# Pairwise field products: the stores move from SyncE's queue to GpSimd's, and VectorE's first tile is peeled off its loop

### What is the reference?

```python
N_DIM, EMB = 32, 64
PAIRS = np.array(list(itertools.combinations(range(N_DIM), 2)))   # 496 pairs
xi, xj = x[:, PAIRS[:, 0]], x[:, PAIRS[:, 1]]                     # x: (2048, 32, 64) float32
out = jnp.einsum('bpe,pfe->bpf', xi, W) * xj                      # W: (496, 64, 64), out: (2048, 496, 64)
```

### Which lines change?

The loop of stores stands in GpSimd's program, after the two instructions that build the identity matrix, with the same waits and the same slices; SyncE keeps the loads of W and of the first x tile, and the last wait for all stores. The credits are gone. VectorE's first tile stands in front of its loop with the waits on stores of an earlier tile left out, its loop runs from the odd tile to the next even one, and its last tile stands behind the loop.

```diff
--- before.py
+++ after.py
@@ -70,9 +70,6 @@
               {0: [(2, False)], 1: [(3, False)], 2: [(4, False), (5, False)], 3: [(0, True)], 4: [(1, True)]}]
 
 
-CREDITS = [c for waits in PLACE_FREE[0].values() for c, same in waits if not same]
-
-
 FLIPS = {21: 0, 25: 1, 29: 2, 33: 3}
 
 
@@ -131,19 +128,9 @@
                 a, b = w_start(couples[0]) * E, w_end(couples[-1]) * E
                 sp.dma_start(w_sb[:, a:b], w[a * P:b * P].rearrange("(p n) -> p n", p=P)).then_inc(w_in[c], 16)
 
-            def tile(t, turn, odd):
-                for c, couples in enumerate(STORES):
-                    a, b = first_pair(2 * couples[0]), first_pair(2 * couples[-1] + 2)
-                    at = PLACE[odd][c]
-
-                    sp.wait_ge(drained, SLOTS + t * NSTEP + STORE_END[c] + 1)
-                    sp.dma_start(out_rows[bass.ds(t * P, P), a * E:b * E],
-                                 staging[:, at * E:(at + b - a) * E]).then_inc(stored[odd][c], 16)
-
-            each_tile(sp, tile)
             for odd in range(2):
                 for c in range(len(STORES)):
-                    sp.wait_ge(stored[odd][c], 16 * (TILES // 2 + (odd and c in CREDITS)))
+                    sp.wait_ge(stored[odd][c], 16 * (TILES // 2))
 
         @block.gpsimd
         def _(pool):
@@ -151,6 +138,17 @@
             pool.wait_ge(ones_set, 1)
             nc.gpsimd.affine_select(out=ident[:], in_=ident[:], compare_op=ALU.is_equal, fill=0.0, base=0,
                                     pattern=[[-1, P]], channel_multiplier=1).then_inc(ident_set, 1)
+
+            def tile(t, turn, odd):
+                for c, couples in enumerate(STORES):
+                    a, b = first_pair(2 * couples[0]), first_pair(2 * couples[-1] + 2)
+                    at = PLACE[odd][c]
+
+                    pool.wait_ge(drained, SLOTS + t * NSTEP + STORE_END[c] + 1)
+                    nc.gpsimd.dma_start(out_rows[bass.ds(t * P, P), a * E:b * E],
+                                       staging[:, at * E:(at + b - a) * E]).then_inc(stored[odd][c], 16)
+
+            each_tile(pool, tile)
 
         @block.scalar
         def _(act):
@@ -232,10 +230,8 @@
         def _(dve):
 
             dve.sem_inc(drained, SLOTS)
-            for c in CREDITS:
-                dve.sem_inc(stored[1][c], 16)
-
-            def tile(t, turn, odd):
+
+            def tile(t, turn, odd, first=False):
                 dve.wait_ge(x_in[odd], 16 * (turn + 1))
                 begun = -1
                 for k, pieces in enumerate(STEPS):
@@ -244,9 +240,9 @@
                         if STORE_OF[m] > begun:
                             begun = STORE_OF[m]
                             for c, same in PLACE_FREE[odd].get(begun, ()):
-                                of = odd if same else 1 - odd
-                                tiles = turn + (1 if same else odd)
-                                dve.wait_ge(stored[of][c], 16 * (tiles + (of and c in CREDITS)))
+                                if same or not first:
+                                    of = odd if same else 1 - odd
+                                    dve.wait_ge(stored[of][c], 16 * (turn + (1 if same else odd)))
                     dve.wait_ge(multiplied, t * NSTEP + k + 1)
                     at = 0
                     for m, a, n, own in pieces:
@@ -268,7 +264,11 @@
                         at += n + own
                     done.then_inc(drained, 1)
 
-            each_tile(dve, tile)
+            tile(0, 0, 0, True)
+            with dve.Fori(0, ROUNDS - 1) as i:
+                tile(2 * i + 1, i, 1)
+                tile(2 * i + 2, i + 1, 0)
+            tile(TILES - 1, ROUNDS - 1, 1)
 
 
 def kernel(r_x, L0_rec_W):
```

### What did one profiled run look like?

How to read it: one execution, slowest core, us unless ns; L and a number is a source line. 1 busy time by engine, 2 the same in 40 slices (tenths; PEclk the granted TensorE clock), 3 DMA queues, 4 the chain that set the end, 5 groups by cost and what they waited for, 6 DMA issues and landing times.

```text
span 684.6 us, 8668 instructions
## 1 busy us (share of the span) xinstructions
PE 595.6 (87%) x2800; PEld 260.2 (38%) x2800; DVE 591.2 (86%) x880; ACT 41.1 (6%) x69; POOL 0.7 (0%) x6
## 2 busy tenths in 40 slices
PE   6969997979979799797989979799897988979991
PEld 3323342524334243343525424244342424434240
DVE  3959997979979799897989989799797989979992
ACT  2000000101001010000100001010010100001010
POOL 0000000000000000000000000000000000000000
PEclk9989999999999999998998999899999999999996
DMA  8999999999999999999999999999999999999996
GB/s 363 418 431 428 435 421 438 426 433 420 422 431 423 420 412 413 426 408 444 393 408 428 411 428 428 430 398 407 429 418 427 419 414 425 398 435 430 418 429 279
DMA packets 17429, 285.29 MB, mean 417 GB/s; under 512 B 1936, under 2 KB 1936, under 8 KB 2832
## 3 DMA queue, kind: packets, MB, share of 16 engines
q1 hardware_dynamic: 15264, 269.49, 93.1%
q10 hardware_dynamic: 2160, 15.73, 5.4%
HBM read 25.17 MB, written 260.05 MB: 417 GB/s over the span
## 4 chain that ended last, share of the span: by engine, by line
DMA 37%; DVE 30%; issue 20%; PE 9%; DVEq 1%; SPq 0%
DMA out<-staging 37%; DVE staging L263 26%; PE products L217 9%; DVE staging L265 4%; DMA x_sb<-x 1%; PE turned L186 1%; DVEq L250 0%; SPq L140 0%; DVEq L92 0%; DVEq L123 0%; DVEq L249 0%
## 5 line engine op out<-in xcount | busy, mean ns | idle before, releaser
L263 DVE TENSOR_TENSOR staging<-products,x_sb 128x768 f32<-128x768 f32 (+6 forms) x624 | 575.2, 972 | 79.7 <-DMA out<-staging 55.4
L217 PE MATMUL products<-w_sb,left 64*128 64x384 f32 (+5 forms) x2528 | 558.6, 552 | 68.0 <-DVE staging L263 58.6
L217 PEld LDWEIGHTS products<-w_sb,left 64*128 64x128 f32 x2528 | 230.0, 193 | 366.2 <-DVE staging L263 220.4
L159 ACT COPY left<-turned 128x512 f32<-128x512 f32 x68 | 39.8, 585 | 625.0 <-PE turned L186 625.0
L265 DVE TENSOR_TENSOR staging<-products,x_sb 128x64 f32<-128x64 f32 x256 | 54.6, 219 | 0.0
L186 PE MATMUL turned<-ident,x_sb 128*128 128x128 f32 x272 | 46.0, 296 | 5.8 <-DMA x_sb<-x 5.8
L186 PEld LDWEIGHTS turned<-ident,x_sb 128*128 128x128 f32 x272 | 30.1, 146 | 43.0 <-issue 42.6
L159 ACT ACT_TABLE_LOAD x1 | 1.3, 1283 | 0.8 <-PEq L294 0.8
L152 POOL TENSOR_SCALAR_AFFINE_SELECT ident<-ident 128x128 f32<-128x128 f32 x1 | 0.3, 292 | 0.1
L150 POOL MEMSET ident<- 128x128 f32 x1 | 0.2, 204 | 0.3 <-POOLq L294 0.3
L294 POOL MEMSET const-bfloat16-1.0<- 128x1 bf16 x1 | 0.1, 101 | 0.0
## 6 DMA issues: line engine op xcount, KB each, us to landing
out<-staging SPq DMA_DIRECT2D x16, 3520.0 KB, 16.6
out<-staging SPq DMA_DIRECT2D x16, 3008.0 KB, 12.6
out<-staging SPq DMA_DIRECT2D x16, 2784.0 KB, 14.9
out<-staging SPq DMA_DIRECT2D x16, 2496.0 KB, 13.0
out<-staging SPq DMA_DIRECT2D x16, 2112.0 KB, 15.7
out<-staging SPq DMA_DIRECT2D x16, 1952.0 KB, 15.9
x_sb<-x ACTq DMA_DIRECT2D x15, 1024.0 KB, 12.5
w_sb<-w SPq DMA_DIRECT2D x2, 1152.0 KB, 20.9
```

The source lines that it names most:

```text
L159: nc.scalar.copy(left[odd][:, b * BATCH:(b + 1) * BATCH, :].rearrange("p m b -> p (m b)"), turned[b % 2][:, :]).then_inc(left_set, 1)
L217: done = nc.tensor.matmul(products[slot][:, half, at * E:(at + size) * E], left[odd][rows, m, :], w_sb[rows, col:col + size * E], start=Tr ...
L263: done = nc.vector.tensor_tensor(dst, products[slot][:, :, at * E:(at + n) * E], right, ALU.mult)
```

### What were the times without the change?

| | |
|---|---|
| time, median of 3 runs | 686.64 us (686.15 to 686.65) |
| the profiled execution | 686.73 us, span 684.6 us |
| TensorE matmul busy | 595.6 us (87%) |
| VectorE busy | 591.2 us (86%) |
| ScalarE busy | 41.1 us (6%) |
| GpSimd busy | 0.7 us (0%) |
| DMA | 285.29 MB, mean 417 GB/s over the span |

### Did it help?

Change in run time: +0.62%.

The kernel after takes 690.8 us (690.46 to 690.88) against 686.6 us; the ratio is 1.0062, with a 95% interval of 1.0044 to 1.0079. It is slower by 4.2 us. The profiled execution took 690.46 us, its span 688.8 us against 684.6 us.

The account below looks back on a forecast made before the run. The prediction took the DMA engines, full at 423 GB/s, to bound the kernel: 686.6 us + 0 in the loop + about 1 us for software descriptors at start and end = 687.5 us, range 682 to 697.

Parts of the forecast that it names:

- No change and slower by over 0.2%: Whole kernel: two of three outcomes; within 0.2% had chance 0.38, slower by over 0.2% 0.38.
- A later issue disappears in the backlog: Loop stores: a GpSimd issue one or two microseconds slower hides behind some 5 us of queued work; 0 us.
- The W loads on another queue only reorder work: Start: the first store, on another queue, competes with the last W chunks, reordering work rather than adding any.
- The peeled first tile costs nothing: VectorE's first tile: it runs the same instructions and only drops waits that were already granted.
- One microsecond for software descriptors at start and end: Start and end of the kernel: software descriptors from GpSimd charged at about 1 us in total.
- The strongest way to slower: Loop: late descriptors or inefficient packets idle the engines 1 us in each of 16 tiles, about 703 us; slower 0.38.
- The rate per packet that a faster time needed: DMA engines: a faster time needs a rate above 423 GB/s; 1% gives about 680 us; faster by over 0.2%: 0.24.

### Why was the prediction right in its range and wrong in its mechanism for the end?

The forecast was 687.5 us, within or just above no change, with a range of 682 to 697; measured were 690.8 us against 686.6 us. The forecast was missed by 3.3 us, and all of the miss is at the end of the program. That the range held is luck, owed to its width: the cases named beside it were engines idle in every tile and another rate per packet, and nothing in the sum gave 4 us. No change and slower by over 0.2% had been given the same chance, 0.38.

**Main cause.** The loss of 4.2 us is the drain of GpSimd in the barrier that ends the program, where each engine drains and then all meet. All stores have landed at 684.4 us in both traces; GpSimd's drain, which in the kernel before was over in the first 1.5 us, now ends at 688.2 us, and SyncE waits 4.3 us at the barrier instead of 0.2: 3.8 of the 4.2 us are the drain behind the landing, some 0.4 more pass between GpSimd's two semaphore instructions of the barrier. With the first tile of VectorE peeled and the stores left on SyncE the kernel took 686.41 us against 686.51 us, so the peeling has no part in it. With the last of the 16 tiles stored from SyncE and the other 15 from GpSimd, the drain was over at 653.9 us and the kernel took 687.73 us; the 1.2 us that are left came with a later end of the stores (685.7 us), not with the barrier.

**"A later issue disappears in the backlog": right.** The prediction held that the DMA engines set the pace, at a share of 1.00 and 423 GB/s between 60 and 340 us, and that some 5 us of queued work hide a slower issue. GpSimd's issue takes 0.53 us (SyncE's 0.33) and the last store's starts at 671.56 us, where SyncE's started at 671.08; the share stayed at 1.00 and the rate at 422 GB/s, and VectorE ended its last product at the same 670.9 us. The Trainium skill, page "DMA: Bandwidth & Descriptors", section "Issuing engines are not separate DMA queues", says that DMAs of all issuing engines run on the same 16 DMA engines and interleave; this trace agrees, as the stores end at 684.4 us either way.

**"The W loads on another queue only reorder work": right.** The prediction held that W chunks which now meet the first stores on the engines are delayed without adding work. The last two W chunks landed 33.4 and 43.1 us after their issue in place of 20.4 and 23.1, and VectorE's last product still started at 670.7 us.

**"The peeled first tile costs nothing": right.** With it alone the kernel took 686.41 us against 686.51 us.

**"One microsecond for software descriptors at start and end": the failed step.** The prediction charged about 1 us, without a row to size it by. The end cost 4.1 us, and none of it lies where the prediction put it, before the last landing. It followed the path of the data, issue, queue, landing, and stopped at the last landing. It didn't ask what the issuing engine itself still has to do after it before the program may end. The drain takes time of its own: when GpSimd was made to wait for all landings before it drained, the drain still took 7.9 us, and the kernel 694.61 us. It goes by the number of stores, or by what they carry: with all 96 stores from GpSimd 4.1 us of waiting at the barrier were added, with only the 48 of the last eight tiles 2.1 us, and with only the six of the last tile none (SyncE waits 0.2 us, as before). Behind the landing of GpSimd's last store the drain went on for 3.9, 2.0 and 0.3 us, and for 3.8 us where 90 stores left from GpSimd and the drain was over in mid-run.

**The strongest way to slower that was named,** engines idle once per tile for about 703 us, didn't occur: the DMA share between 60 and 340 us stayed at 1.00. The rate per packet that a faster time needed didn't change either (422 GB/s against 423).

What stays open: what the drain does for each store, whether it goes by stores or by their packets, and why about half of it doesn't get done before the last landing. A longer head start doesn't help: with 48 stores from GpSimd 2.0 us were left, whether they were the last 48 and the drain began 12.5 us ahead of the landing or the first 48 and it began 20.8 us ahead. Nor does it go by the lag of the last DMA engine (below), which was no longer with 96 stores (three slices of 0.625 us) than with the 48 of the last eight tiles (four).

### What carries over to other kernels?

When work is moved to another engine, look at the barrier that ends the program as well as at the path of the data: an engine that was finished at the start may now be the last to arrive. Many DMAs issued from GpSimd leave it a drain. Behind its last landing that grew here by some 40 ns per store of 2 to 3.5 MB, an estimate from 3.9 us with 96 stores and 0.3 us with 6. It is free when later work of other engines covers it, and exposed when GpSimd issues the last ones, and a wait placed in front of the drain exposes all of it (7.9 us here). Splitting one stream of stores over two queues in time isn't free either where a ring of buffers needs the oldest ones back first: the stores ended 0.7 to 2.7 us later here.

### What did the runs show of the hardware?

GpSimd's DRAIN in the final barrier took 16.5 us in the kernel after, and 7.9 us where everything had landed before it began. The Trainium skill, page "VectorE: DVE Perf Modes", section "The DRAIN you can't avoid", describes the drains that the runtime adds at a program's beginning and end as about 12 ns on all engines. The barrier here is the kernel's own, and its drains in the kernel after took 7 ns on SyncE, 600 and 614 ns on TensorE and ScalarE, 1,470 ns on VectorE and 16.5 us on GpSimd; for it the measurement decides.

The stores of the kernel before end at the rate of a single DMA engine. Its DMA rate from 665 to 690 us, in 40 slices of 0.625 us:

```profile
DMA  1999909990999099999999000000000000000000
GB/s 64 511 511 567 535 32 566 566 566 0 566 570 570 36 406 441 441 441 406 441 441 433 27 27 27 27 27 27 27 0 0 0 0 0 13 0 0 0 0 0
```

After the slice with 433 GB/s come seven with 27, which is a sixteenth of it: for 4.4 us one engine of sixteen works alone (the records show one packet under way at a time, 16.9 KB in 0.63 us). That is as large as the whole loss of this change, and it was there before it. In the kernel after, the full rate lasts longer and the tail is shorter, but it ends in the same slice:

```profile
GB/s 518 288 383 479 447 488 317 424 531 428 317 428 535 428 321 428 360 454 378 414 441 433 433 433 135 54 27 27 27 0 0 0 0 0 0 0 0 0 0 13
```

In the kernel with the last tile from SyncE, whose last stores come after a change of queue, this tail is one slice long, though the stores there end later (685.7 us), as they start later:

```profile
GB/s 616 0 511 511 511 511 256 256 511 511 511 535 71 535 570 535 178 428 570 535 178 428 433 433 419 433 433 433 433 433 27 0 0 0 0 0 0 0 0 0
```
